# Attention part rewritten and the split of the shared weights taken off GpSimd, in a gated attention and mixture-of-experts kernel

## The chip, the cores and the metric

The kernel runs on one core of a Trainium2 chip. The metric is the device time of one execution in microseconds (us), lower is better. A profiled execution gives the span from the first to the last instruction; its own device time lies a little above the span.

## The reference

`x` is (4, 256, 256), that is 1024 token rows of 256. Two parts follow each other, each added to `x` through a tanh gate.

```python
# attention weights over 256 image positions
kv  = ctx @ W_k.T + b_k                       # (4, 256, 64)
out = einsum('bij,bjd->bid', layernorm(x), kv)
sim = einsum('bid,bjd->bij', out, kv) * 256**-0.5
sim = (sim - mean(sim)) * rsqrt(var(sim) + 1e-6) * ln_gamma + ln_beta
x   = x + tanh(g_xattn) * softmax(sim)
# feed-forward part: a shared block and 8 experts, 2 of them for each token
h   = layernorm(x)
top, idx = top_k(h @ router_w, 2); scores = softmax(top)
shared   = (silu(h @ w_gate) * (h @ w_up)) @ w_down      # width 1024
expert_e = (silu(g) * u) @ w2[e], with g, u = split(h @ w1[e])   # width 512
x   = x + tanh(g_ffn) * (sum over the 2 experts of score * expert + shared)
```

## The kernel before

All five engines run their own instruction list, written out by hand, with semaphores between them. Rows of tokens lie in 8 tiles of 128 partitions (`NT = 8`, halves of `HT = 4`).

**Attention part.** TensorE makes the values `kvc`, the keys `kvT`, the products `oT` and the similarities into PSUM banks. VectorE takes the statistics of `x` and of the similarities, does the inverse roots by a shift and three Newton steps (`rsqrt`, 11 dependent instructions, each waited for by `link`), centres the similarities (`centred`, L457), finds the row maxima (`largest`, L475), ScalarE scales (L804) and takes the exponentials (L809). `attended`, `stats_of`, `norm_variance` and `normed` (L550) give the normalised `h`. TensorE transposes it (`trans_h`), ScalarE and VectorE split it into a high and a low half-precision part (`hT_high`, `hT_low`).

**Shared weights.** The gate and up weights (two arrays of 128 x 2048) are squared on ScalarE for their norm (`shared_square`, L779), scaled on GpSimd (L332), rounded on ScalarE (`shared_high`, L784), and the remainder is taken on GpSimd (L336). The first `up` slot waits for `lows_ready` 2.

**Shared stage.** 24 slots in `SLOTS` (L232): 8 `up` slots (12 matmuls each, L1016 to L1018), 4 `down` slots (16 matmuls of 32-bit, L1030), then again 8 and 4 for the second half of the tokens. ScalarE does a Silu (L842) and VectorE a product (L693) for each `up` slot; VectorE adds each `down` result (L708). Slots are numbered 0 to 23 below.

**Expert weights under it.** The 8 experts' weights come through `stage`, two buffers, into half-precision high and low parts. Expert e takes: DMA `raw1(e)`, `raw2(e)` (L260, L263); ScalarE `sq1` and `sq2` (L759, L764); TensorE `norm1` and `norm2` (L943, L948); VectorE `scale1` and `scale2` (L393 to L395); ScalarE `high1` and `high2` (L769, L774); VectorE `low1` and `low2` (L407, L412). `prepare` puts them into slots counted back from `BASE[e]`: `sq1` at BASE-3, `sq2`, `norm1` and `scale1` at BASE-2, `high1`, `norm2` and `scale2` at BASE-1, `high2`, `low1` and `low2` at BASE. Within a slot every engine does its `up` or `down` work first, and VectorE does `scale1`, `scale2`, `low1`, `low2` in that order, whichever experts they are of. `raw1(e)` waits for `low1` of expert e-2, which frees its buffer. `BASE` is (2, 5, 8, 11, 14, 16, 20, 22).

**Routing.** `top_two`, `pick`, `scores`, `starts`, `slots`, `places`, `loads` and so on, on VectorE, by slot in the table `routing` (L687), with `prefix` and `table` on TensorE.

**Expert stage.** From slot 23's end, 23 blocks of 128 gathered rows: GpSimd gathers (L340), TensorE does `up` and `down` (L1062, L1084, L1087), GpSimd adds the block's rows into the output by an accumulating DMA (L359), each after the one before has landed.

## Time and profile before

| | us |
|---|---|
| median of 3 runs (lowest, highest) | 261.22 (258.68, 262.06) |
| device time of the profiled execution | 261.11 |
| its span | 259.3 |
| busy: TensorE, VectorE, ScalarE, GpSimd | 219.8, 165.5, 131.6, 81.3 |
| first matmul of slot 0 | 52.78 |
| first matmul of the expert stage | 140.07 |
| mean granted TensorE clock | 0.928 of 2.4 GHz |

The engines' busy shares are means over stages with different limits. The times within the span, in us from its start, are what the rows further down use. The last 119 us are the expert stage.

### The profile page before, as it was taken

To read this page: it belongs to the slowest core of one execution; us is meant where nothing else is said; L and a number is where in the kernel's file an instruction comes from. 1 tells how busy PE (TensorE), PEld (TensorE's weight loads), DVE (VectorE), ACT (ScalarE), POOL (GpSimd) and SP (SyncE) were. 2 spreads that over 40 slices of the span, in tenths; PEclk is the share of its full clock that TensorE was granted. 3 is DMA by queue.
4 is the path that set the end of the run, shared out by engine and by line. 5 is a ranking of instruction groups with operands and counts; after the bars stand their busy time and mean duration, and the time that the engine had idled before them with its cause. 6 is when DMAs were issued, how large, how long until landed. Compare 5 with 4: busy or idle time off the path is not lost.

```text
span 259.3 us, 4079 instructions
## 1 busy us (share of the span) xinstructions
PE 219.8 (85%) x1215; PEld 136.9 (53%) x1217; DVE 165.5 (64%) x439; ACT 131.6 (51%) x205; POOL 81.3 (31%) x69
## 2 busy tenths in 40 slices
PE   8983053599898999799899899999999999999940
PEld 2552021365543886344687566657566566566620
DVE  3588999978838899999398354444534544445420
ACT  1228370576838958798861343443444435434320
POOL 5005549000000000005120156465555564652422
PEclk9898559599769999999999999999999999999995
DMA  5799600202423460637800323324324333242231
GB/s 148 267 383 403 220 3 0 81 0 82 153 94 106 147 236 15 228 100 252 274 24 1 100 43 48 76 40 61 61 40 62 61 50 72 40 61 40 23 41 20
DMA packets 17550, 26.93 MB, mean 104 GB/s; under 512 B 2018, under 2 KB 13666, under 8 KB 17538
## 3 DMA queue, kind: packets, MB, share of 16 engines
q1 hardware_dynamic: 13122, 20.74, 23.5%
q0 software_dynamic: 4416, 6.03, 14.0%
q8 instruction: 7, 0.11, 0.2%
q14 instruction: 5, 0.04, 0.0%
HBM read 21.39 MB, written 5.37 MB: 103 GB/s over the span
## 4 chain that ended last, share of the span: by engine, by line
PE 62%; DVE 20%; ACT 6%; DMA 6%; issue 4%; POOLq 1%; DVEq 0%; ACTq 0%
PE bank L1062 20%; PE bank L1084 6%; DMA out_rows<-stage,rows 6%; PE bank L1030 4%; PE bank L1016 4%; PE bank L1018 4%; PE bank L1017 4%; PE bank L889 3%; PE bank L1074 3%; PE bank L1087 3%; ACT w1h L759 3%; PE bank L993 2%; DVE w1l L407 2%; PE bank L910 2%; DVE mid L475 2%
## 5 line engine op out<-in xcount | busy, mean ns | idle before, releaser
L1062 PE MATMUL bank<-w1h,mid 128*128 x184 | 59.2, 379 | 0.2
L340 POOL DMA_INDIRECT mid<-h_rows,rows x23 | 25.4, 1106 | 98.5 <-DVE rows L660 73.8
L359 POOL DMA_INDIRECT out_rows<-stage,rows x23 | 36.5, 1589 | 49.5 <-DVE stage L731 45.9
L721 DVE SCALAR_TENSOR_TENSOR xT_sb<-bank,act_f,sg 128x512 f32<-128x512 f32 x23 | 17.3, 751 | 30.6 <-PE bank L1062 30.6
L1062 PE MATMUL bank<-w1l,mid 128*128 x92 | 34.9, 379 | 0.0
L865 ACT ACTIVATE stage<-bank,y_f 128x256 f32<-128x256 f32 x23 | 10.9, 473 | 45.5 <-PE bank L1087 45.5
L1030 PE MATMUL bank<-wd_sb,early 128*128 128x256 f32 x128 | 29.4, 383 | 0.0
L1062 PEld LDWEIGHTS bank<-w1h,mid 128*128 128x128 f16 x184 | 18.0, 98 | 21.0 <-issue 3.3
L731 DVE SCALAR_TENSOR_TENSOR stage<-bank,y_fl,stage 128x256 f32<-128x256 f32 x23 | 11.1, 484 | 27.8 <-DMA out_rows<-stage,rows 16.3
L857 ACT ACTIVATE sg<-bank,silu_f 128x512 f32<-128x512 f32 x23 | 15.8, 687 | 21.2 <-PE bank L1062 21.2
L889 PE MATMUL bank<-warm 128*128 128x512 bf16 x44 | 14.7, 506 | 13.4 <-ACT mid L809 12.1
L1016 PE MATMUL bank<-hTh,wsh 128*128 128x512 f16 x64 | 25.4, 396 | 0.0
L1018 PE MATMUL bank<-hTh,wsl 128*128 128x512 f16 x64 | 25.3, 395 | 0.0
L1017 PE MATMUL bank<-hTl,wsh 128*128 128x512 f16 x64 | 25.3, 395 | 0.0
L1030 PEld LDWEIGHTS bank<-wd_sb,early 128*128 128x128 f32 x128 | 23.7, 190 | 2.9
L1084 PE MATMUL bank<-w2h,stage 128*128 x92 | 21.4, 273 | 1.5 <-DVE stage L725 1.5
L1084 PE MATMUL bank<-w2l,stage 128*128 x92 | 21.4, 273 | 0.0
L407 DVE SCALAR_TENSOR_TENSOR w1l<-stage,wscale,w1h 128x1024 f16<-128x1024 f32 x16 | 19.8, 1278 | 0.0
L769 ACT ACTIVATE w1h<-stage,wscale 128x2048 f16<-128x2048 f32 x8 | 16.0, 1994 | 1.4 <-DVE wscale L395 1.4
L725 DVE SCALAR_TENSOR_TENSOR stage<-stage,bank 128x512 f16<-128x512 f16 x23 | 15.7, 681 | 1.5 <-ACT stage L861 1.0
L889 PEld LDWEIGHTS bank<-warm 128*128 128x128 bf16 x45 | 5.4, 125 | 20.7 <-ACT mid L809 11.8
L759 ACT ACTIVATE w1h<-stage 128x2048 f16<-128x2048 f32 x8 | 15.2, 1900 | 0.5 <-DMA stage<-in_w 0.5
(187 smaller groups left out, 377.1 us busy)
## 6 DMA issues: line engine op xcount, KB each, us to landing
stage<-in_w SPq DMA_DIRECT2D x24, 512.0 KB, 4.8
xT_sb<-in_xT SPq DMA_DIRECT2D x2, 512.0 KB, 5.2
x_sb<-in_x SPq DMA_DIRECT2D x2, 512.0 KB, 6.2
w1l<-in_wg SPq DMA_DIRECT2D x1, 1024.0 KB, 10.8
w1l<-in_wu SPq DMA_DIRECT2D x1, 1024.0 KB, 12.8
wd_sb<-in_wd SPq DMA_DIRECT2D x1, 1024.0 KB, 13.1
h_rows<-xT_sb SPq DMA_DIRECT2D x2, 512.0 KB, 2.9
out_rows<-x_sb SPq DMA_DIRECT2D x2, 512.0 KB, 5.3
```

Source lines behind the costliest of these rows:

```text
L340: pool.indirect_dma_start(out=xg[b % 3], out_offset=None, in_=h_dram, in_offset=bass.IndirectOffsetOnAxis(ap=rows[:, b:b + 1], axis=0)).th ...
L359: pool.indirect_dma_start(out=out, out_offset=bass.IndirectOffsetOnAxis(ap=rows[:, b:b + 1], axis=0), in_=ysb[b % 3], in_offset=None, comp ...
L407: dve.scalar_tensor_tensor(w1l[:, e, k, :], stage[:, e % 2, k * F2:(k + 1) * F2], wscale[:, 0, e:e + 1], w1h[:, e, k, :], ALU.mult, ALU.su ...
L721: dve.scalar_tensor_tensor(act[:, :], bank[2][:, :], act_f[:, bass.ds(i, 1)], sg, ALU.mult, ALU.mult).then_inc(act_ready, 1)
L759: se.activation(w1h[:, e, :, :].rearrange("p k f -> p (k f)"), stage[:, e % 2, 0:N1], ACT.Square, accum_out=sumsq[:, 0, e:e + 1]).then_inc ...
L889: pe.matmul(bank[b][:, :], warm[:, 0:P], warm[:, :], start=True, stop=True)
L1016: pe.matmul(b[:, :], wh_, hTh[:, k, cols], start=(k == 0), stop=False)
L1017: pe.matmul(b[:, :], wh_, hTl[:, k, cols], start=False, stop=False)
L1018: last = pe.matmul(b[:, :], wl_, hTh[:, k, cols], start=False, stop=(k == KC - 1))
L1030: last = pe.matmul(bank[Y_BANK[n_down % 3]][:, 0:D], saT[:, m, c * P:(c + 1) * P], wd_sb[:, m, :], start=(m == 0), stop=(m == SC - 1))
L1062: last = pe.matmul(bank[(0, 2)[side]][:, :], x_[s][:, k * P:(k + 1) * P], w_[:, bass.ds(e, 1), k, side * F:(side + 1) * F].rearrange("p a ...
L1084: pe.matmul(y[:, 0:D], aTh[:, c * P:(c + 1) * P], w_[:, bass.ds(e, 1), c, :].rearrange("p a d -> p (a d)"), start=(c == 0 and w_ is w2h), ...
```

## The change

- Inputs are laid out on the host by partition: `x`, `xT`, `w1`, `w2`, `wg`, `wu`, `wd` come in as they lie in SBUF; context and key weights come in one DMA, gamma, beta, router weights and gates in one DMA issued by ScalarE. The rows of `h_rows` and of the output lie at p*8 + t instead of t*128 + p. `raw1(e)` is one DMA of 1 MB instead of two of 512 KB, and waits for both halves of `low1(e-2)`.
- The keys are centred (`kmean`), so the similarities have mean zero; the variance of `x` enters as a term added to theirs (`cvar`), and one inverse root per half replaces two. The ScalarE scaling and VectorE `centred` go; `scored` takes their place. For the second half the sum of squares comes from ScalarE. Context, keys and values are done in halves.
- GpSimd does no arithmetic on weights. ScalarE's `shared_high` scales and rounds (in two halves of the columns), VectorE's `shared_low` takes the remainder in four groups of columns.
- Most of the second half's softmax, normalisation and transposes move into slots 0 to 6. `sq1(0)`, before the stage until now, moves into slot 1. `BASE`, the router, prefix, score and routing slots move. The second result of `down` goes to bank 3, which holds the logits, and waits for `dlt_ready`.

```diff
-        SIM_BANK = (0, 1, 5, 7)
-        G_BANK, U_BANK, Y_BANK = (0, 1, 3), (2, 7, 4), (3, 4, 7)
+        SIM_BANK = (0, 1, 3, 6)
+        G_BANK, U_BANK, Y_BANK = (0, 1, 3), (2, 7, 4), (4, 3, 7)
-        BASE = (2, 5, 8, 11, 14, 16, 20, 22)
-        ROUTER_SLOTS = (0, 3)
-        SECOND_HALF_SLOT = 2
-        PREFIX_SLOT = 8
-        SCORE_SLOT = 8
+        BASE = (4, 7, 9, 11, 13, 15, 18, 21)
+        ROUTER_SLOTS = (3, 7)
+        SECOND_HALF_SLOT = 6
+        PREFIX_SLOT = 9
+        SCORE_SLOT = 9
...
             def raw1(e):
-                for k in range(KC):
-                    if e >= 2:
-                        sp.wait_ge(low1_ready, KC * (e - 2) + k + 1)
-                    sp.dma_start(stage[:, e % 2, k * F2:(k + 1) * F2], w1[e, k * P:(k + 1) * P, :]).then_inc(raw1_in[e % 2], 16)
+                if e >= 2:
+                    sp.wait_ge(low1_ready, KC * (e - 1))
+                sp.dma_start(stage[:, e % 2, 0:N1], w1[e]).then_inc(raw1_in[e % 2], 16)
...
-            for m in range(2):
-                pool.wait_ge(scales_ready, m + 1)
-                pool.tensor_tensor(raws[:, m * NS:(m + 1) * NS], raws[:, m * NS:(m + 1) * NS], wide(wscale_s[:, m:m + 1], NS),
-                                   ALU.mult).then_inc(scaleds_ready, 1)
-            for m in range(2):
-                pool.wait_ge(highs_ready, m + 1)
-                pool.tensor_tensor(wsl[:, m, :, :].rearrange("p k f -> p (k f)"), raws[:, m * NS:(m + 1) * NS],
-                                   wsh[:, m, :, :].rearrange("p k f -> p (k f)"), ALU.subtract).then_inc(lows_ready, 1)
...
+            def scored(t):
+                dve.scalar_tensor_tensor(z_sb[:, t, :], sim_of(t), rs[:, t:t + 1], gam_sb, ALU.mult, ALU.mult).then_inc(z_ready, 1)
+            def softmax_in(a, b):
+                scored(a)
+                for t in range(a, b):
+                    if t + 1 < b:
+                        scored(t + 1)
+                    largest(t)
+            def shared_low(g):
+                cols = slice(g * GW, (g + 1) * GW)
+                for m in range(2):
+                    dve.wait_ge(highs_ready, g // 2 * 2 + m + 1)
+                    raw = raws[:, m * NS:(m + 1) * NS].rearrange("p (k f) -> p k f", k=KC)
+                    dve.scalar_tensor_tensor(wsl[:, m, :, cols], raw[:, :, cols], wscale_s[:, m:m + 1], wsh[:, m, :, cols],
+                                             ALU.mult, ALU.subtract).then_inc(lows_ready, 1)
...
+            between = [x_stats(t) for t in range(HT, NT)]
+            rsqrt(rs[:, 0:HT], var[:, 0:HT], 0, HT, between, negative=True)
+            softmax_in(0, HT)
+            x_variance(HT, NT)
+            shared_exponent(0)()
+            settle()
+            shared_scale(0)()
             weights(0, HT)
             for t in range(HT):
                 attended(t)()
+            shared_exponent(1)()
             for t in range(HT):
                 stats_of(t)
...
             normed(0)
-            for t in range(HT, NT):
-                largest(t)()
+            shared_low(0)
             hT_low(0)
-            weights(HT, NT)
-            for t in range(HT, NT):
-                attended(t)()
+            shared_low(1)
+            softmax_in(HT, NT - 2)
...
-            routing = {4: [top_two], 7: [pick], 8: [scores], 9: [starts, slots], 10: [places, score_parts],
+            routing = {8: [top_two, pick], 10: [scores, starts, slots], 11: [places, score_parts],
                        12: [loads, load_parts], 13: [block_experts], 15: [slot_rows], 22: [factors]}
...
+                if s == 0:
+                    softmax_in(NT - 2, NT)
+                if s == 1:
+                    weights(HT, NT)
+                    for t in range(HT, NT):
+                        attended(t)()
+                if s == 2:
+                    shared_low(2)
+                    for t in range(HT, NT):
+                        stats_of(t)
+                    settle()
+                if s == 3:
+                    norm_variance(HT, NT)
+                    rsqrt(rh[:, HT:NT], var[:, HT:NT], HT, NT)
+                    norm_offset(HT, NT)
+                if s == 4:
+                    shared_low(3)
+                    normed(1)
...
             exponentials(0, HT)
-            shared_high(0)
-            shared_high(1)
-            scaled(HT, NT)
+            shared_square(1)
+            for t in range(HT, NT):
+                if t % 2 == 0:
+                    se.wait_ge(sim_done, t // 2 + 1)
+                se.activation(z_sb[:, t, :], sim_of(t), ACT.Square, accum_out=ssim[:, t:t + 1]).then_inc(ssim_ready, 1)
+            for m in range(2):
+                shared_high(m, 0)
...
             hT_high(0)
-            exponentials(HT, NT)
             hT_copy(0)
+            for m in range(2):
+                shared_high(m, 1)
+            exponentials(HT, NT - 2)
...
+                if s == 0:
+                    exponentials(NT - 2, NT)
...
-                    if n_up == 0:
-                        pe.wait_ge(lows_ready, 2)
+                    if hf == 0 and c % 2 == 0:
+                        pe.wait_ge(lows_ready, 2 * (c // 2 + 1))
...
+                    if n_down == 1:
+                        pe.wait_ge(dlt_ready, 1)
```

## Rows read from the trace of the kernel before

**Rows 1.** Busy time by stretch: length, then PE, PEld, DVE, ACT, POOL, clock, DMA, GB/s.
```profile
52.80:140.10 87.30, 82.50 (x423) 53.01 (x422) 71.87 (x206) 64.38 (x76) 6.74 (x4) 0.96 0.39 127
140.10:259.30 119.20, 107.23 (x687) 68.24 (x685) 51.49 (x99) 44.91 (x90) 55.25 (x42) 0.97 0.31 51
```

**Rows 2.** Timeline, attention part: start us, length us, engine, line, operation.
```profile
21.77 3.60 POOL L332 TENSOR_TENSOR w1l<-w1l,wscale_s 128x2048 f32<-128x2048 f32 x1 [17.43 <-DVE wscale_s L423]
21.85 3.53 DVE L388 SCALAR_TENSOR_TENSOR r_y<-r_q,r_y 128x4 f32<-128x4 f32 x1
...
25.81 0.16 DVE L388 SCALAR_TENSOR_TENSOR r_y<-r_q,r_y 128x4 f32<-128x4 f32 x1
26.00 0.16 DVE L386 TENSOR_TENSOR r_p<-r_y 128x4 f32<-128x4 f32 x1
...
29.43 3.81 DVE L475 CUSTOM_DVE_ANT_0 mid<-mid,gambet 128x256 f32<-128x256 f32 x1
...
36.74 8.38 POOL L336 TENSOR_TENSOR wsl<-w1l,wsh 128x2048 f16<-128x2048 f32 x2 [3.78 <-ACT wsh L784]
...
38.94 2.19 DVE L497 TENSOR_SCALAR var<-mvh 128x4 f32<-128x4 f32 x1
41.16 3.98 DVE L383 TENSOR_SCALAR r_y<-var 128x8 int32<-128x8 int32 x1
```

**Rows 3.** Timeline, the way into slot 0 and its length, and a `down` slot.
```profile
15.11 1.99 PE L918 MATMUL bank<-early 64*128 64x256 f32 x8
...
47.64 1.38 DVE L550 TENSOR_SCALAR xT_sb<-x_sb,rh,offh 128x256 f32<-128x256 f32 x4
...
52.78 0.38 PE L1016 MATMUL bank<-hTh,wsh 128*128 128x512 f16 x1
...
55.37 1.85 PE L955 MATMUL bank<-rw_sb,mid 128*128 128x8 f32 x16
...
136.61 3.62 PE L1030 MATMUL bank<-wd_sb,early 128*128 128x256 f32 x16
```

**Rows 4.** Groups by line: count, busy us, mean ns, idle before and releaser.
```profile
L769 ACT ACTIVATE w1h<-stage,wscale 128x2048 f16<-128x2048 f32 x8 | 16.0, 1994 | 1.4 <-DVE wscale L395 1.4
L759 ACT ACTIVATE w1h<-stage 128x2048 f16<-128x2048 f32 x8 | 15.2, 1900 | 0.5 <-DMA stage<-in_w 0.5
L774 ACT ACTIVATE w2h<-stage,wscale 128x1024 f16<-128x1024 f32 x8 | 9.1, 1141 | 3.1 <-DVE wscale L395 3.1
L764 ACT ACTIVATE w2h<-stage 128x1024 f16<-128x1024 f32 x8 | 8.4, 1045 | 0.0
L842 ACT ACTIVATE sg<-bank,up_f 128x512 f32<-128x512 f32 x7 | 4.8, 685 | 5.5 <-PE bank L1018 5.3
L842 ACT ACT_TABLE_LOAD x2 | 2.6, 1283 | 0.0
```

**Rows 5.** Timeline, one turn of a stage buffer, columns as in Rows 2.
```profile
101.10 2.48 DVE L407 SCALAR_TENSOR_TENSOR w1l<-stage,wscale,w1h 128x1024 f16<-128x1024 f32 x2
...
102.41 1.52 SPq L260 DMA_DIRECT2D stage<-in_w  x2
...
108.18 1.91 ACT L759 ACTIVATE w1h<-stage 128x2048 f16<-128x2048 f32 x1
...
110.23 0.38 PE L943 MATMUL bank<-sumsq,ones 128*128 128x1 f32 x2 [0.32 <-ACT w1h L759]
...
112.03 2.47 DVE L407 SCALAR_TENSOR_TENSOR w1l<-stage,wscale,w1h 128x1024 f16<-128x1024 f32 x2
```

**Rows 6.** DMA issues from 66 to 75: count, KB each, median us to landing.
```profile
stage<-in_w SPq DMA_DIRECT2D x3, 512.0 KB, 4.7
```

**Rows 7.** Clock around an idle stretch of TensorE, columns as in Rows 1.
```profile
68.00:69.00 1.00, 0.13 (x2) 0.04 (x1) 1.00 (x1) 1.00 (x3) 0.00 (x0) 0.72 0.93 332
...
75.00:76.00 1.00, 1.00 (x6) 0.38 (x5) 0.41 (x1) 1.00 (x2) 0.00 (x0) 0.87 0.00 0
```

**Rows 8.** DMA issues of the whole page: the accumulating output DMA.
```profile
out_rows<-stage,rows POOLq DMA_INDIRECT x23, 3.8
```

More of the change, by code:

```diff
@@ L3, with gated_attention_moe @@
 from contextlib import ExitStack
-def gated_attention_moe(nc, x, xT, ctxT, wkT, bk, gamma, beta, g_att, g_ffn, rw, w1, w2, wg, wu, wd, out):
+def gated_attention_moe(nc, x, xT, ctx_w, bk, small, w1, w2, wg, wu, wd, out):
     f32 = mybir.dt.float32
@@ L450, in sim_stats @@
+            for t in range(HT):
+                x_stats(t)()
+            settle()
+            x_variance(0, HT)
             def sim_stats(t):
@@ L552, in _, with shared_product @@
             normed(0)
-            for t in range(HT, NT):
-                largest(t)()
+            shared_low(0)
             hT_low(0)
-            weights(HT, NT)
-            for t in range(HT, NT):
-                attended(t)()
-            for t in range(HT, NT):
-                stats_of(t)
-            settle()
+            shared_low(1)
+            softmax_in(HT, NT - 2)
+            def shared_product(hf, c, n):
+                dve.wait_ge(ssilu_ready, n + 1)
+                dve.scalar_tensor_tensor(saT[:, c, :], bank[U_BANK[turn(hf, c)]][:, :], up_f[:, 1:2], sgs[turn(hf, c)],
+                                         ALU.mult, ALU.mult).then_inc(sact_ready, 1)
             def top_two():
@@ new lines, in _, with keys @@
+            se.dma_start(wk_sb[C:C + 1, :], bk).then_inc(bk_in, 16)
+            se.dma_start(params[:, :], small).then_inc(gate_in, 16)
+            def keys(hf):
+                b = hf * 2
+                se.wait_ge(kmean_done, hf + 1)
+                se.activation(kmean[:, b:b + 2], bank[6][0:C, b:b + 2], ACT.Copy).then_inc(kmean_ready, 1)
+                se.wait_ge(kmean_ready, hf + 1)
+                for b in range(b, b + 2):
+                    last = se.activation(kvT_sb[:, b * TB:(b + 1) * TB], bank[(0, 5)[hf]][0:C, (b % 2) * TB:(b % 2 + 1) * TB],
+                                         ACT.Identity, bias=kmean[:, b:b + 1])
+                last.then_inc(kvT_ready, 1)
@@ L806, in exponentials @@
+            rows_out(0)
+            values(1)
+            keys(1)
+            rows_out(1)
+            se.wait_ge(gate_in, 16)
+            se.activation(tanhs[:, :], gates, ACT.Tanh).then_inc(tanh_ready, 1)
+            shared_square(0)
             def exponentials(a, b):
@@ L920, in similarity, with norm_shared @@
                     last.then_inc(sim_done, 1)
-            for b in range(3):
+            pe.wait_ge(ctx_in, 16)
+            values(0)
+            pe.wait_ge(bk_in, 16)
+            pe.wait_ge(ones_row, 1)
+            keys(0)
+            for b in range(2):
                 ctx_rows(b)
+            values(1)
             for t in range(HT):
                 similarity(t)
-            ctx_rows(3)
+            keys(1)
+            for b in range(2, 4):
+                ctx_rows(b)
             for t in range(HT, NT):
                 similarity(t)
-            pe.wait_ge(consts, 1)
-            for m in range(2):
+            def norm_shared(m):
                 pe.wait_ge(sqs_ready, m + 1)
-                if m:
-                    pe.wait_ge(scales_ready, m)
-                pe.matmul(bank[6][:, 2 * E + m:2 * E + m + 1], ones[:, :], sumsq_s[:, m:m + 1], start=True, stop=True).then_inc(norms_done, 1)
+                pe.matmul(bank[2][:, m:m + 1], ones[:, :], sumsq_s[:, m:m + 1], start=True, stop=True).then_inc(norms_done, 1)
             def norm1(e):
                 pe.wait_ge(sq1_ready, e + 1)
-                pe.wait_ge(scales_ready, 2)
                 if e:
                     pe.wait_ge(scale2_ready, e)
+                else:
+                    pe.wait_ge(z_ready, NT)
                 pe.matmul(bank[6][:, e:e + 1], ones[:, :], sumsq[:, 0, e:e + 1], start=True, stop=True).then_inc(norm1_done, 1)
@@ L951, in router @@
                 pe.wait_ge(hT_ready, KC * (hf + 1))
+                pe.wait_ge(z_ready, NT)
                 for t in range(HT):
```

281 lines of the change are left out of this document (135 added, 146 removed).

## The prediction

> **What bounds the kernel now.** I read the busy time by stretch first, then the chain that ended last, then the timelines of the stretches that it names, and last the groups by line for durations. Three stretches must be kept apart.
>
> The expert stage, the last 119.2 us, keeps TensorE busy for 107.2 of them [rows 1]. Its code is the same in both kernels, so it costs the change nothing unless its DMAs slow down.
>
> The shared stage lies between 52.8 and 140.1. TensorE is busy for 82.5 of its 87.3 us [rows 1], but busy includes matmuls at half clock. Counted at full clock the stage's own work is about 78: 16 `up` slots of 2.6, read from slot 0's start to the router's [rows 3], 8 `down` slots of 3.5 to 3.6 [rows 3], and some 8 for router, norms, transposes and tables. The other 9 us are waits and half clock.
>
> In the attention part VectorE sets the time, and it is held up. An inverse-root step of 0.16 us, the next starting 0.2 later, takes 3.53 just while GpSimd multiplies the shared weights; `largest` takes 3.81, and two more small steps 2.19 and 3.98 during GpSimd's subtraction [rows 2]. Less their normal 0.2 to 0.4 each, that is about 12.5 us of pure stall on the path to `normed`, which begins at 47.64 [rows 3].
>
> **The attention part after.** All four stalls go with GpSimd's work. The price on VectorE is `shared_low`: 8 instructions of 512 columns, at 1.24 us for 1024 [rows 5], so 0.62 each, 5.0 in all, 1.3 of it before `hT_low(0)`. The nearest other bound is nothing saved from a split form and 1.28 each if a strided 512 cost as much as 1024. I take 0.62.
>
> Keys, values and context in halves let the second pair of first-half similarities end near 15 instead of 17.1 [rows 3]; the new small pieces (`kmean`, key copies with a bias) cost between nothing and 0.6 us each by ScalarE's 0.69 for 512 columns [rows 4], and lie beside context rows. From 15: two statistics left, aggregation and addition to 16.6; 11 inverse-root steps at 0.2 with the four statistics of `x` in between, 3.2, to 19.9; `softmax_in`, 4 times 0.75, to 22.9; exponents, weights and `attended` to 26.1; `stats_of`, scales and variance to 29; one inverse root, 2.2, and its two followers to 31.4. There `normed` begins, 16.2 earlier than 47.64. ScalarE's squares of the second half end near 28 and wait for nobody. Then `normed` 1.4, `shared_low(0)` 1.3, `hT_low(0)` 1.4, and slot 0 starts near 36.1, against 52.78 [rows 3]: 16.7 us won up to here. GpSimd's queue has only its gathers left. SP issues fewer and larger DMAs, and the two that ScalarE now issues (0.5 us each, as SP's half of the 1.52 for a pair that waits in between [rows 5] bounds it by 0.8) go out while it has nothing else to do.
>
> **The shared stage after, slot by slot.** It takes up what was moved into it. On ScalarE per expert: 1.9, 1.9, 1.05 and 1.05, the spacing of Rows 4's four kinds back to back, 5.9 in all; each `up` slot adds a Silu of 0.6 [rows 4].
>
> Slots 0 to 2. ScalarE has to copy `hT`, do two more `shared_high`, two exponentials, load the Silu table, one Silu (to 41.4), load back for the last two exponentials, load again, Silu 1 (to 46.4), and only then `sq1(0)`, to 48.3. TensorE ends slot 1 at 41.3, waits 0.9 for the product, ends slot 2 at 44.8 and waits 3.6 for `norm1(0)`. Each load is 1.28 [rows 4], and the change has two more than before. The Trainium skill, "ScalarE: Activation LUTs", section "Table sets: the hidden batching unit", says to do all calls of one set together and puts a load at about 2.7 us in its example, which speaks against splitting the exponentials. The trace's load is less than half of that; by the page this point would come 2.8 later than by the row.
>
> A wait of that kind has its second price. Before, after a router and 1 us of idle, the granted clock fell to half (a mean of 0.72 in the microsecond from 68) and came back in the microsecond from 75 [rows 7]. I take 1.5 us of lost work here, between nothing and 3.
>
> Slots 3 to 7. Slot 3 ends at 52.6, router at 54.4, slot 4 at 57.1, slot 5 at 59.7. Silu, `high2(0)` and `sq1(1)` reach 60.8: TensorE waits 1.3. `scale1(1)` on VectorE is behind `shared_low(3)`, `normed(1)`, both lows of expert 0 and a product, until 65.8: it waits 1.4. Slot 7 and the second router end at 70.2; `sq1(2)`, behind `hT_copy` and `high1(1)`, ends at 72.1: 1.9.
>
> Slots 8 to 13: a ring. `scale1` of expert e+1 falls in the same slot as `low1(e)` where BASE rises by 2, and goes first. So `low1(e-1)` frees a buffer, `raw1(e+1)` lands, then `sq1(e+1)`, norm and scale, then `low1(e)`, and again. One such turn before took 10.9 us, `low1` at 101.10 to `low1` at 112.03, with `sq1` and norm between [rows 5]. A turn now: landing of 1 MB, 1.9 + 0.1, norm and scale 0.5, `low1` 2.5. Half the size landed in 4.7 as the median of issues that queue behind each other [rows 6]; in the turn above the second half was issued at about 103.6 and was there by 108.18. I take 4.6, between 3.9 and 6. A turn is then 9.6. Before, BASE rose by 2 only at experts 4 to 5 and 6 to 7; now it does so four times in a row from expert 1. From `low1(1)` (ends 76.0) the next ones end at 85.8, 95.2 and, with the table work, 106.7, while TensorE's slots between need 7.1 (two `down`) or 5.3 (two `up`).
> The Trainium skill, "DMA: Bandwidth & Descriptors", section "Anatomy of one DMA — SWDGE (gpsimd) path", gives a DMA 2.0 us plus its bytes over 436 GB/s. That makes an estimate of 4.4 for 1 MB against my 4.6, and four turns 0.8 shorter; no row here shows a lone 1 MB DMA.
>
> TensorE therefore waits: 3.0 in slot 9 for `dlt_ready` (`top_two` stands behind both lows of expert 1), 2.2 at `norm1(4)`, 3.9 at `norm1(5)`, where a fallen clock adds some 1.3. After the ring: 1.6, 0.8 and 1.1 behind ScalarE at experts 6 and 7. Slot 16 ends near 112, slot 20 starts at 123.5, slot 23 ends at 138.3.
>
> Waits: 0.9 + 3.6 + 1.3 + 1.4 + 1.9 + 3.0 + 2.2 + 3.9 + 1.6 + 0.8 + 1.1 = 21.7; half clock 2.8; work 77.7. The stage is 102.2 us instead of 87.3, 14.9 longer.
>
> **The sum.** -16.7 + 14.9 = -1.8. Span 257.5. The profiled execution before took 261.11 for a span of 259.3, 1.8 outside it, and lies 0.1 below its median of 261.22. So 259.4 for a run like it; I say 259.5.
>
> **The rivals.** (a) *The stage doesn't lengthen that much*: the waits are half of mine, since landings take 3.9 (0.7 less on each of four turns, 2.8), no clock falls (2.8), and each engine runs ahead over the `down` slots. For it: before, with the same expert work, only 9 us were lost. Against it: ScalarE was busy for 64.4 of 87.3 [rows 1], and some 11 us of work (three loads instead of one at its start, squares, highs and exponentials) now lie inside. Waits of 11 and no half clock give 259.5 - 13.5 = 246. Between this and mine lie 250 to 255.
> (b) *Slower, by the output's DMA*: rows of one block now lie 8 KB apart instead of 1. An accumulating DMA lands in 3.8 us [rows 8], is issued after the last has landed and the next block's sum is there (an estimate of 0.5 more for both), and a block takes 107.2 / 23 = 4.65 of TensorE [rows 1]. From a landing 0.35 longer it decides; at 4.7 the 23 blocks cost 0.55 each more, 12.7 us: 272. Nothing in the trace shows such a dependence.
> (c) *Slower, by longer turns*: the 1 MB lands in 6, adding 1.4 to each of four turns and a longer half clock: 259.5 + 5.6 + 2 = 267.
> (d) *The change doesn't do what it says*: VectorE stays slow in the attention part although GpSimd is quiet. The lengths of the four long steps match GpSimd's two operations [rows 2], so I give it next to nothing; it would be 272.
>
> **How the numbers follow.** Mine, between 255 and 264: 0.52. (a), 244 to 255: 0.33. (b) 0.05, (c) 0.08, (d) 0.02. The median of three runs can tell 2% (5.2 us) from no change: faster is below 256.0, slower above 266.4. Faster: all of (a) but a little of its upper end, and a little of mine, 0.34. Slower: (b), (d) and a good half of (c), 0.13. Same: 0.53. Leaving out the lower part of (a), below 250, and (b) and (d) makes 250 to 267.
>
> **What would show it.** VectorE's small steps at 0.2 throughout; slot 0 starting near 36; Silu 0 near 41 and `sq1(0)` ending near 48, with TensorE idle from about 45; distances of 9 to 11 us between the `low1` of experts 1 to 4; slot 9 waiting for VectorE. The expert stage's length should be 119.2. I am wrong if slot 0 starts after 40 (the first part was mis-sized), if `low1(4)` ends before 100 (no ring), or if the expert stage is longer than 121 (rival b).

## The result, and the profile after

The changed kernel takes 263.19 us as the median of 20 runs (260.62 to 270.82), the kernel before 261.24 as the median of 20 (257.40 to 262.55). The ratio is 1.0112, with a 95% interval of 1.0076 to 1.0149: about 2.9 us slower, less than the 2% that were asked about, but surely not faster. The forecast was 259.5, 1.7 below before, with a range of 250 to 267. The range held, the sign did not.

The profiled execution took 261.18, for a span of 259.4 (before: 261.11 and 259.3). It lies 2.0 below the median: its mean granted clock is 0.959, while executions at 0.946 took 263.2 to 264.2. The readings below are of this execution: they explain a span that differs from before's by 0.1, and not the last 2.0 of the median.

Busy time by stretch of the changed kernel, columns as in Rows 1: shared stage, expert stage, and then stretches in the places where the clock fell.

```profile
34.10:140.50 106.40, 86.65 (x423) 54.58 (x422) 79.30 (x230) 71.55 (x87) 4.01 (x4) 0.94 0.29 104
140.50:259.40 118.90, 107.25 (x687) 68.22 (x685) 50.67 (x92) 45.08 (x90) 54.84 (x42) 0.98 0.31 51
46.00:48.00 2.00, 1.84 (x7) 0.88 (x8) 2.00 (x5) 1.73 (x5) 0.00 (x0) 0.71 0.00 0
48.00:50.00 2.00, 2.00 (x6) 0.76 (x5) 2.00 (x6) 0.00 (x0) 0.00 (x0) 0.50 0.00 0
...
72.00:74.00 2.00, 2.00 (x6) 1.59 (x5) 2.00 (x2) 2.00 (x3) 0.00 (x0) 0.50 0.00 0
...
102.00:104.00 2.00, 1.93 (x6) 1.01 (x7) 2.00 (x5) 2.00 (x4) 0.00 (x0) 0.50 0.00 0
104.00:106.00 2.00, 2.00 (x6) 0.72 (x5) 1.97 (x6) 0.67 (x2) 0.00 (x0) 0.50 0.00 0
106.00:108.00 2.00, 2.00 (x11) 0.90 (x10) 2.00 (x3) 0.16 (x1) 0.00 (x0) 0.50 0.28 33
```

Against [rows 1]: the expert stage is as long as before (118.9 and 119.2), so rival (b), the slower output DMA, is out. The shared stage starts 18.7 us earlier and is 19.1 longer. TensorE idles for 106.40 - 86.65 = 19.8 us in it, where before it idled for 4.8, and it runs at 1.2 GHz (0.50) instead of 2.4 in three places: from 46.7 to 50.2, from 70.7 to 74.3 and from 101.3 to 108.3. Before, it did so in one place, that of [rows 7], from 68.5 to 75.2 in finer stretches of the same trace.

VectorE on the way to slot 0, timeline of the changed kernel (start, length, engine, line, operation):

```profile
17.95 0.16 DVE L381 SCALAR_TENSOR_TENSOR rs<-r_q,r_y 128x4 f32<-128x4 f32 x1
18.15 0.88 DVE L459 SCALAR_TENSOR_TENSOR mid<-bank,rs,params 128x256 f32<-128x256 f32 x2
...
26.84 0.17 DVE L375 TENSOR_SCALAR r_y<-var 128x8 int32<-128x8 int32 x1
...
29.32 1.38 DVE L548 TENSOR_SCALAR xT_sb<-x_sb,rh,offh 128x256 f32<-128x256 f32 x4
30.62 1.41 DVE L502 SCALAR_TENSOR_TENSOR wsl<-w1l,wscale_s,wsh 128x512 f16<-128x512 f32 x2
```

The four stalls of [rows 2] are gone: every inverse-root step takes 0.16 or 0.17 (two are shown). `normed` starts at 29.32 instead of 47.64 [rows 3], and slot 0 at 34.09 instead of 52.78. A `shared_low` instruction takes 0.70.

ScalarE in slots 0 to 2, timeline of the changed kernel:

```profile
37.20 1.28 ACT L868 ACT_TABLE_LOAD   x1
38.50 0.69 ACT L868 ACTIVATE sg<-bank,up_f 128x512 f32<-128x512 f32 x1
39.21 1.28 ACT L830 ACT_TABLE_LOAD   x1
...
42.24 1.28 ACT L868 ACT_TABLE_LOAD   x1
43.53 0.69 ACT L868 ACTIVATE params<-bank,up_f 128x512 f32<-128x512 f32 x1
44.12 1.90 ACT L766 ACTIVATE w1h<-stage 128x2048 f16<-128x2048 f32 x1
```

The jam that was forecast is there. ScalarE loads its function tables three times, for Silu, for the last two exponentials and for Silu again, and the squares of expert 0 end at 46.1, 12 us after slot 0. Here is what TensorE, and ScalarE's squares, waited for between 34 and 140 (waits of the changed kernel: us in total, times, longest):

```profile
PE bank L979 <- ACT w1h L766: 15.2, 7, 4.5
ACT w1h L766 <- DMA stage<-in_w: 9.7, 3, 4.2
PE bank L984 <- DVE wscale L391: 2.1, 2, 1.3
PE bank L1074 <- DVE dlt L568: 1.9, 1, 1.9
```

And one turn of the ring, timeline of the changed kernel, to be laid beside [rows 5]:

```profile
92.69 2.47 DVE L403 SCALAR_TENSOR_TENSOR w1l<-stage,wscale,w1h 128x1024 f16<-128x1024 f32 x2
...
95.19 0.33 SPq L264 DMA_DIRECT2D stage<-in_w  x1
...
100.02 1.91 ACT L766 ACTIVATE w1h<-stage 128x2048 f16<-128x2048 f32 x1 [2.22 <-DMA stage<-in_w]
...
102.07 0.59 PE L979 MATMUL bank<-sumsq,ones 128*128 128x1 f32 x2 [4.47 <-ACT w1h L766]
```

One turn goes so: the pair of low parts frees the buffer, the load of 1 MB lands (4.8), the squares follow (1.9), then the norm, for which TensorE idled 4.47 us. The turns of experts 1 to 4 start at 71.89, 82.53, 92.69 and 104.31: 10.6, 10.2 and 11.6 apart.

So the profile reads as forecast place by place, but for the clock. What it can't say is what the stage would do if one of these waits were taken away, and which part of the change made them.

### The profile page after: what moved, and what is told of

It reads as the page before. It is cut to its first block, busy times and chain, and to the rows that moved or that the text cites. A ratio compares the mean times of both kernels' runs of the same rounds, so it can differ in the third digit from the quotient of the medians.

```text
span 259.4 us, 4072 instructions
## 1 busy us (share of the span) xinstructions
PE 220.5 (85%) x1218; PEld 137.2 (53%) x1219; DVE 155.3 (60%) x425; ACT 133.8 (52%) x214; POOL 62.4 (24%) x66
## 4 chain that ended last, share of the span: by engine, by line
PE 59%; DVE 16%; ACT 10%; DMA 9%; issue 3%; POOLq 1%; DVEq 0%; ACTq 0%
PE bank L1106 20%; PE bank L1074 9%; PE bank L1128 6%; DMA out_rows<-stage,rows 6%; DVE w1l L403 4%; DMA stage<-in_w 4%; ACT w1h L766 3%; PE bank L1118 3%; PE bank L1131 3%; PE bank L1058 2%; PE bank L1060 2%; PE bank L1059 2%; PE bank L1030 2%; PE bank L917 2%; DVE early L558 2%
## 5 line engine op out<-in xcount | busy, mean ns | idle before, releaser
L328 POOL DMA_INDIRECT mid<-h_rows,rows x23 | 22.7, 989 | 141.2 <-DVE rows L657 114.5
L347 POOL DMA_INDIRECT out_rows<-stage,rows x23 | 36.1, 1570 | 50.6 <-DVE stage L738 47.6
L1074 PE MATMUL bank<-wd_sb,early 128*128 128x256 f32 x128 | 30.9, 398 | 1.9 <-DVE dlt L568 1.9
L1074 PEld LDWEIGHTS bank<-wd_sb,early 128*128 128x128 f32 x128 | 25.0, 199 | 5.4 <-DVE dlt L568 2.0
L1060 PE MATMUL bank<-hTh,wsl 128*128 128x512 f16 x64 | 26.0, 407 | 0.0
L403 DVE SCALAR_TENSOR_TENSOR w1l<-stage,wscale,w1h 128x1024 f16<-128x1024 f32 x16 | 19.8, 1277 | 0.0
L979 PE MATMUL bank<-sumsq,ones 128*128 128x1 f32 x16 | 3.2, 272 | 15.2 <-ACT w1h L766 15.2
L1118 PE MATMUL bank<-ident,xT_sb 128*128 128x128 f32 x92 | 13.9, 273 | 0.7 <-DVE xT_sb L728 0.7
```

Of the source, the lines that this page charges most:

```text
L328: pool.indirect_dma_start(out=xg[b % 3], out_offset=None, in_=h_dram, in_offset=bass.IndirectOffsetOnAxis(ap=rows[:, b:b + 1], axis=0)).th ...
L347: pool.indirect_dma_start(out=out, out_offset=bass.IndirectOffsetOnAxis(ap=rows[:, b:b + 1], axis=0), in_=ysb[b % 3], in_offset=None, comp ...
L403: dve.scalar_tensor_tensor(w1l[:, e, k, :], stage[:, e % 2, k * F2:(k + 1) * F2], wscale[:, 0, e:e + 1], w1h[:, e, k, :], ALU.mult, ALU.su ...
L1060: last = pe.matmul(b[:, :], wl_, hTh[:, k, cols], start=False, stop=(k == KC - 1))
L1074: last = pe.matmul(bank[Y_BANK[n_down % 3]][:, 0:D], saT[:, m, c * P:(c + 1) * P], wd_sb[:, m, :], start=(m == 0), stop=(m == SC - 1))
L1118: last = pe.transpose(bank[6][:, c * P:(c + 1) * P], act[:, c * P:(c + 1) * P], ident[:, :])
```

## The experiments

Ratios are to the kernel before, measured beside each; the changed kernel is 1.0112. "Less" and "more" are against the changed kernel's 263.19 and by medians, where nothing else is said. By ratios the same difference can come out up to 1 us otherwise.

| run | what | us | ratio, 95% interval |
|---|---|---|---|
| e1 | low parts ahead of scales | 258.72 | 0.9928 (0.9883 to 0.9974) |
| e2 | squares of expert 0 early | 262.07 | 1.0096 (1.0042 to 1.0149) |
| e3 | dummy matmuls | 260.81 | 0.9993 (0.9952 to 1.0033) |
| e4 | exponentials ahead of slot 0 | 258.72 | 0.9937 (0.9894 to 0.9979) |
| e5 | kernel before, GpSimd's passes out | 251.42 | 0.9663 (0.9607 to 0.9720) |
| e6 | changed kernel, GpSimd's passes back | 269.68 | 1.0343 (1.0271 to 1.0415) |
| e7 | raw weights in two DMAs | 263.39 | 1.0134 (1.0071 to 1.0197) |
| e8 | e1, e3 and e4 together | 259.08 | 0.9961 (0.9914 to 1.0007) |
| e9 | bases of before | 265.26 | 1.0142 (1.0083 to 1.0202) |
| e10 | e9 and e4 | 260.21 | 0.9971 (0.9928 to 1.0015) |
| e11 | e10 and e1 | 261.90 | 1.0009 (0.9972 to 1.0047) |
| e12 | whole plan of before | 249.74 | 0.9574 (0.9526 to 0.9622) |
| e13 | second half's attention ahead | 262.75 | 1.0059 (1.0021 to 1.0096) |
| e14 | e12 with the late bases | 261.76 | 1.0011 (0.9969 to 1.0053) |

**e1: the ring's order.**

```diff
-                prepare(s, (2, scale1_of), (1, scale2_of), (0, low1_of), (0, low2_of))
+                prepare(s, (0, low1_of), (2, scale1_of), (1, scale2_of), (0, low2_of))
```

> The changed kernel with one order turned round on VectorE: in a slot, low1 of expert e goes before scale1 of expert e+1. Ring theory: low1 no longer waits for the norm of the next expert's weights, so raw1(4) and raw1(5) are issued up to 5 us earlier, ScalarE's 9.7 us of waiting for the DMA nearly vanish, and TensorE's waits at norm1(4) and norm1(5) (2.5 and 4.5 us) shrink by half or more; scale1 comes 2.4 later, which gives some back. 4 to 6 us less than the changed kernel, a ratio near 0.99 to the kernel before. Rival (ScalarE's load bounds the stage, whatever the order): less than 1.5 us.

It measured 4.5 us less by the medians, 4.8 by the ratios, as expected. The order in which `scale1` of the next expert stands ahead of `low1` costs the changed kernel that much.

**e2: squares of expert 0 ahead of slot 0.**

```diff
+            sq1_of(0)
+            sq2_of(0)
             hT_high(0)
...
-                prepare(s, (1, high1_of), (0, high2_of), (3, sq1_of), (2, sq2_of))
+                prepare(s, (1, high1_of), (0, high2_of), (3, lambda e: e and sq1_of(e)), (2, lambda e: e and sq2_of(e)))
```

> The changed kernel with sq1(0) and sq2(0) put back ahead of the stage, into ScalarE's idle 4.2 us before the first transposes. TensorE's wait of 3.7 us at norm1(0) goes. Theory: norm2(0) in the next slot then waits for scale1(0), which stands on VectorE behind the second half's weights, sums and statistics until about 50.4, so that only about 2 us are won there; the half clock in slot 3 (1.9 us) goes or hides under that wait. 2 to 3 us less. Rival (that wait and the half clock are all there is): 5.6 us less.

It measured 1.1 less, 0.4 by the ratios, within the interval nothing. The wait of slot 2 is gone, but slot 3 waits 2.15 for its product behind the table loads instead. The first low part of expert 0 starts 1.5 us earlier, that of expert 3 no earlier (92.77 against 92.69). A wait taken out of the start was paid again in the ring. A miss for my theory.

**e3: dummy matmuls at the ends of slots 2, 7 and 13**, 36 in all, into a bank that nobody uses at that time. They do no useful work.

```diff
+                if s == 2:
+                    pe.wait_ge(hT_ready, KC)
+                    warm_up(14, 5)
...
+                if s == 7:
+                    warm_up(6, 5)
+                if s == 13:
+                    pe.wait_ge(load_ready, 1)
+                    warm_up(16, 5)
```

> The changed kernel with dummy matmuls on TensorE in three of its waits (14 at the end of slot 2, 6 of slot 7, 16 of slot 13), which keep its clock up and nothing else. Theory: slots 3 and 14 at full clock win 1.9 and 2.6 us, slot 8's 1.6 is hidden behind the wait for VectorE's dlt; a part of the rest is taken by other engines: 3 to 4.5 us less, the granted clock from 0.945 to above 0.97. Rival (half clock lies beside waits for others and costs nothing): within 1 us.

It measured 2.4 less, 3.1 by the ratios. The busy time from 40 to 140, first of the changed kernel:

```profile
40.00:140.00 100.00, 80.82 (x395) 52.01 (x396) 76.21 (x221) 65.70 (x78) 4.01 (x4) 0.93 0.31 111
```

and then of the kernel with the dummy matmuls:

```profile
40.00:140.00 100.00, 87.49 (x440) 55.14 (x443) 77.45 (x224) 66.79 (x79) 4.02 (x4) 0.97 0.31 112
```

The granted clock rises from 0.93 to 0.97: with TensorE kept busy through its waits, about half of the clock's loss is gone, though it does no more useful work. The three falls are gone, but there are two others, from 92 and from 112.5. Each comes within 2 us of the end of an untreated wait for ScalarE's squares, of 2.62 and 2.15. A wait that is left can take the clock down in its turn.

**e4: all exponentials ahead of slot 0.**

```diff
-            softmax_in(HT, NT - 2)
+            softmax_in(HT, NT)
...
-            exponentials(HT, NT - 2)
+            exponentials(HT, NT)
```

(their twins in slot 0 go on both engines.)

> The changed kernel with all four exponentials of the second half ahead of slot 0, so two table loads fewer (2 x 1.28). Theory: Silu 0 comes 1 us later, Silu 1 2.5 earlier, and sq1(0), norm1(0), scale1(0) and all behind them 2.5 earlier: 2.5 to 4 us less. Rival (VectorE's 1.5 us more before slot 0 delays as much as the loads cost): within 1 us.

It measured 4.5 less, a little more than the 2.5 to 4 of the theory: two table loads of 1.28 and the wait between them are out of the ring's start. The first low part of expert 0 starts at 56.31 instead of 59.40, and the expert stage at 137.64 instead of 140.48, which is 2.8; the rest of the 4.5 is in no trace.

**e5 and e6: GpSimd's passes alone.** e5 takes them out of the kernel before, gives their work to ScalarE and VectorE, and leaves everything else:

```diff
-                pool.tensor_tensor(raws[:, m * NS:(m + 1) * NS], raws[:, m * NS:(m + 1) * NS], wide(wscale_s[:, m:m + 1], NS),
-                                   ALU.mult).then_inc(scaleds_ready, 1)
...
-                pool.tensor_tensor(wsl[:, m, :, :].rearrange("p k f -> p (k f)"), raws[:, m * NS:(m + 1) * NS],
-                                   wsh[:, m, :, :].rearrange("p k f -> p (k f)"), ALU.subtract).then_inc(lows_ready, 1)
...
+                if s in (0, 1, 3):
+                    shared_low((0, 1, None, 2)[s] + 1)
```

e6 puts them back into the changed kernel, where ScalarE and VectorE lose that work again.

> The kernel before with one thing changed: GpSimd's four weight passes are gone. ScalarE makes the high parts out of the raw weights with its scale, and VectorE makes the low parts by one scaled subtraction, in four column groups (one ahead of slot 0, one each in slots 0, 1 and 3). The attention part, the order of the stage and the place of the expert weights' ring stay as before. Stalls theory: the four stalls of VectorE, 3.53, 3.81, 8.38 and 3.98 us, go, and about 1.4 us of new work per group comes to VectorE, 1.4 of it ahead of slot 0. Slot 0 then starts 10 to 15 us before 52.8. If the stage behind it kept its 87.3 us the time would fall by 10 or more. My theory from the changed kernel (the expert ring holds the stage: it needs about 86 us from the first low part of expert 0 to the last, wherever slot 0 starts) says that the earlier start is kept only as far as the ring starts earlier with it; the ring here starts with slot 1 as before, so it goes forward with slot 0: 6 to 12 us less (ratio 0.955 to 0.977). Rival, the shared stage is limited by something that does not move (table loads, clock, waits for low parts): within 3 us of before.

> The changed kernel with GpSimd's scaling and subtraction put back (same column halves, ScalarE then waits for the scaled weights; VectorE's four groups of low parts are gone). This is the change without its headline. Theory (GpSimd's passes stop VectorE's small steps): the stalls of 3.5 to 4 us on VectorE's steps of 0.16 us are back, slot 0 starts 6 to 12 us later than the 34.1 of the changed kernel; since the stage behind it is stretched by the ring and not by VectorE, part of it is given back: 3 to 9 us slower than the changed kernel, ratio to before 1.02 to 1.045. Rival (GpSimd is worth nothing, since the ring alone sets the end): the same as the changed kernel, 1.005 to 1.015.

Both came out as the first theory said. (The ring's 86 us in the expectation of e5 are 71 in the changed kernel's trace, 59.40 to 130.53.) e5 is 8.8 us faster than before by its ratio: slot 0 starts 10.7 us earlier, at 42.08, and the expert stage starts 9.0 earlier, at 131.06. e6 is 6.5 more (6.0 by the ratios). Its VectorE, timeline of the attention part:

```profile
21.80 3.53 DVE L488 TENSOR_SCALAR einv<-einv,tanhs 128x4 f32<-128x4 f32 x1
...
28.99 3.32 DVE L502 TENSOR_SCALAR var<-mvh 128x4 f32<-128x4 f32 x1
32.34 2.04 DVE L545 SCALAR_TENSOR_TENSOR var<-ssim,cvar 128x4 f32<-128x4 f32 x1
34.42 2.05 DVE L386 TENSOR_SCALAR r_y<-var 128x8 int32<-128x8 int32 x1
```

and its GpSimd in the same stretch:

```profile
21.70 3.60 POOL L329 TENSOR_TENSOR w1l<-w1l,wscale_s 128x2048 f32<-128x2048 f32 x1 [17.33 <-DVE wscale_s L430]
28.68 3.60 POOL L329 TENSOR_TENSOR w1l<-w1l,wscale_s 128x2048 f32<-128x2048 f32 x1 [3.38 <-DVE wscale_s L430]
32.24 4.20 POOL L336 TENSOR_TENSOR wsl<-w1l,wsh 128x1024 f16<-128x1024 f32 x2
```

Each VectorE step that runs beside a GpSimd operation here ends with it (the last row groups two of 2.1 us each). So the part of the change that its name tells is worth about 9 us in one kernel and 6.5 in the other. What makes the changed kernel slower must be in the rest: against e5 it starts slot 0 another 8.0 us earlier, and is 11.8 us slower.

**e7: the load in halves.**

```diff
-                if e >= 2:
-                    sp.wait_ge(low1_ready, KC * (e - 1))
-                sp.dma_start(stage[:, e % 2, 0:N1], w1[e]).then_inc(raw1_in[e % 2], 16)
+                for k in range(KC):
+                    if e >= 2:
+                        sp.wait_ge(low1_ready, KC * (e - 2) + k + 1)
+                    sp.dma_start(stage[:, e % 2, k * F2:(k + 1) * F2], w1[e][:, k * F2:(k + 1) * F2]).then_inc(raw1_in[e % 2], 16)
```

> The changed kernel with the load of an expert's first weights as two DMAs of 512 KB again, each let go when its half of the staging buffer is read (as before), and not one of 1 MB let go at the end of the second low part. Ring theory: the first half starts about 0.7 us earlier and both have landed 1 to 1.5 us earlier than the one of 1 MB (4.8 us from issue), and ScalarE's waits for that load in the turns of experts 2, 3 and 4 (4.24, 3.24, 2.22 us) shrink by about that each; 2 to 4 us less than the changed kernel, ratio 0.997 to 1.004. Rival (two DMAs on one queue land no earlier than one): no difference, 1.007 to 1.015.

No difference (1.0134 against 1.0112): the rival was right. The timeline shows the first of the two DMAs issued 1.2 us earlier:

```profile
73.15 1.52 SPq L265 DMA_DIRECT2D stage<-in_w  x2
75.54 0.33 SPq L268 DMA_DIRECT2D stage<-in_w  x1
79.66 1.91 ACT L767 ACTIVATE w1h<-stage 128x2048 f16<-128x2048 f32 x1 [4.86 <-DMA stage<-in_w]
```

where the changed kernel has

```profile
74.39 0.33 SPq L264 DMA_DIRECT2D stage<-in_w  x1
75.59 0.33 SPq L267 DMA_DIRECT2D stage<-in_w  x1
...
79.09 1.91 ACT L766 ACTIVATE w1h<-stage 128x2048 f16<-128x2048 f32 x1 [4.24 <-DMA stage<-in_w]
```

The squares start 6.5 us after the first issue instead of 4.7, so nothing is won. The second of the pair was let go only at 74.3, when the one of 1 MB was (74.39); why it landed later than that one is not shown.

**e8: three winners together.** The edits are those of e1, e3 and e4.

> The changed kernel with three edits that each won alone: VectorE takes the first low part of expert e ahead of the scales of its slot (alone 4.8 us less than the changed kernel), the exponentials of the last two tiles stand ahead of slot 0 (4.6 less), and dummy matmuls at the ends of slots 2, 7 and 13 keep the clock up (3.1 less). Dummy matmuls do nothing to the output. If they take away different waits they add up: 11 to 13 us less, ratio 0.962 to 0.970. If they compete for the same thing (each shortens the ring's turn, and the next limit is TensorE's own 78 us of work plus its other waits): 6 to 9 us less, ratio 0.977 to 0.990. I expect the second, about 0.98.

0.9961 (4.1 less), no better than e1 or e4 alone; even the cautious 0.977 to 0.990 was too good. The turns of the ring become 12.2, 7.5, 12.8, 11.6 and 7.3 us long: a turn that is quicker is followed by one that waits for the slot in which its squares or scales stand.

At this point I took the ring as the law of the stage: in seven of the eight traces of e1 to e8, and in the two kernels', it took 69 to 72 us from the first low part of expert 0 to expert 7's (74 in e7). The next three runs were made to test it.

**e9, e10, e11: start the ring two slots earlier.**

```diff
-        BASE = (4, 7, 9, 11, 13, 15, 18, 21)
+        BASE = (2, 5, 8, 11, 14, 16, 20, 22)
```

with the early squares of e2; e10 adds e4, e11 adds e1 to that.

> The changed kernel with the places of the expert ring of the kernel before: bases (2, 5, 8, 11, 14, 16, 20, 22) for (4, 7, 9, 11, 13, 15, 18, 21), and the squares of expert 0 ahead of slot 0 (they can no longer stand in slot 1). Ring theory, from six traces: the first low part of expert 0 to the last expert's takes 69 to 72 us whatever the rest does, and the span ends 125 us after the last low part where the last base is 22 (before; before without GpSimd) and 129 where it is 21. The changed kernel starts the first low part 25.3 us after slot 0, the kernel before 12.6. Here it should start about 13 to 16 us after slot 0's 34 (late exponentials and table loads still stand in the way), at 47 to 50 rather than 59.4: 8 to 12 us less than the changed kernel, ratio 0.965 to 0.98. Rival (TensorE's waits and half clock stretch the stage whatever the ring does): within 3 us of the changed kernel, ratio 1.0 to 1.02.

> The same, and all exponentials and their input stand ahead of slot 0 (alone 4.6 us less than the changed kernel). Two table loads of 1.28 us and a wait fall out of slots 0 and 1, where the ring now starts. Ring theory: the first low part 13 us after slot 0, at 47 to 48; 10 to 14 us less than the changed kernel, ratio 0.955 to 0.972. Rival, the ring no longer binds once it starts two slots earlier: no better than the run with the ring alone.

> The same again, and VectorE takes the first low part of a turn ahead of the scales of its slot (alone 4.8 us less than the changed kernel). Where the ring is the limit, each turn's load is let go earlier: 1 to 4 us less than the run without it, ratio 0.945 to 0.968. Rival: with the turns three slots apart the low part waits for nothing, and the order only delays the next scale: 0 to 2 us more.

All three missed, and my theory fell. e9 came out as its rival said (2.1 more), and e11 too: the order that won 4.5 in e1 costs 1.7 here, against e10. Against e4, which has the same exponentials, e10's early bases lose 1.5. In e10 the first low part starts at 49.17, 10 us earlier than in the changed kernel, and expert 7's at 133.56: 84 us and not 71. TensorE's waits have only changed their name. Waits of e10, between 33 and 145:

```profile
ACT w1h L774 <- DVE wscale L391: 11.6, 4, 3.9
PE bank L982 <- DVE wscale L391: 10.9, 3, 4.7
...
PE bank L977 <- ACT w1h L764: 5.1, 2, 4.2
PE bank L1072 <- DVE dlt L568: 2.3, 1, 2.3
```

Now it is VectorE's scales that come late. At 56.83 TensorE has waited 4.7 for a scale of expert 1, which stands behind the second half's variance and inverse root (53.4 to 56.3). The first low part of expert 3 (95.17) starts 18 us after that of expert 2 (77.16): between them VectorE does `top_two` and `pick` (81.1 to 84.0) and `scores`, `starts` and `slots` (90.9 to 95.1), and waits 2.4 and 2.9 for norms. At 103.61 TensorE has waited 4.6 for a scale behind `places` and `score_parts`. So the bases are tied to the places of the routing steps, and these to the place of the second half's attention steps: before, all of these stood earlier.

**e12, e13, e14: the plan as a whole, and its parts.** e12 gives the changed kernel the whole plan of before. The rewritten attention arithmetic and the split without GpSimd stay.

```diff
-        BASE = (4, 7, 9, 11, 13, 15, 18, 21)
-        ROUTER_SLOTS = (3, 7)
-        SECOND_HALF_SLOT = 6
+        BASE = (2, 5, 8, 11, 14, 16, 20, 22)
+        ROUTER_SLOTS = (0, 3)
+        SECOND_HALF_SLOT = 2
...
-            softmax_in(HT, NT - 2)
+            softmax_in(HT, NT)
+            weights(HT, NT)
+            for t in range(HT, NT):
+                attended(t)()
+            for t in range(HT, NT):
+                stats_of(t)
+            settle()
...
-            routing = {8: [top_two, pick], 10: [scores, starts, slots], 11: [places, score_parts],
+            routing = {4: [top_two], 7: [pick], 8: [scores], 9: [starts, slots], 10: [places, score_parts],
```

e13 keeps only the second half's steps and the squares of expert 0 ahead of slot 0 and takes the places of the changed kernel; e14 is e12 with `BASE` of the changed kernel.

> The changed kernel with the whole plan of the stage of the kernel before: the second half's exponentials, weights, attended rows and statistics stand ahead of slot 0 on VectorE and ScalarE, its variance and normed rows in slot 0, its transposes in slot 2, the routers in slots 0 and 3, the routing steps from slot 4, bases (2, 5, 8, 11, 14, 16, 20, 22), squares of expert 0 ahead of slot 0, third and fourth group of low parts in slots 1 and 3. The rewritten attention part and the split weights without GpSimd stay. Plan theory: in the plan of before, the expert stage starts 76 us after the low part of the second half's transposed rows (64.2 and 140.1 before; 55.2 and 131.1 without GpSimd). Here that low part should come at 48 to 52, so the expert stage starts at 124 to 128: 9 to 15 us less than the changed kernel, ratio 0.94 to 0.965. Rival (once slot 0 starts this early TensorE's work of 78 us and what feeds it need about 105 us in any order): 257 to 262, ratio 0.985 to 1.005.

> The same kernel as the one with the whole plan of before, but with the places of the changed kernel for bases, routers, second transposes and routing: only the second half's attention steps are moved ahead of slot 0. If it is their place among the slots of VectorE that costs, this wins most of what the whole plan wins (250 to 255, ratio 0.955 to 0.975). If it is the late places (routers in slots 3 and 7, routing from slot 8, bases from 4), which the late attention steps force, it wins little or loses: 258 to 264, ratio 0.985 to 1.01. I expect the second.

> The kernel with the whole plan of before (249.7 us), but with the expert bases of the changed kernel, (4, 7, 9, 11, 13, 15, 18, 21). Attention ahead of slot 0, routers in slots 0 and 3 and routing from slot 4 stay. If the late bases alone cost (expert 0 starts two slots later, then turns two slots apart that TensorE waits through): 257 to 262, near the changed kernel, and TensorE waits again 10 us or more for ScalarE's squares. If the early routers and routing are what wins and the bases little: 249 to 253. The runs so far have the bases of before with late routers (260.2) and late bases with late routers (262.75), so either can be the one that matters; I expect the first, 257.

e12 measured 249.74: 13.5 less than the changed kernel, 4.3% under the kernel before, and the fastest of all (e5's 251.42 comes next). Between the two profiled executions it is 10.7. Its busy time by stretch, shared stage and expert stage:

```profile
34.10:129.40 95.30, 85.50 (x422) 53.54 (x421) 78.24 (x224) 66.71 (x81) 6.74 (x4) 0.93 0.33 116
129.40:248.70 119.30, 107.33 (x687) 68.19 (x685) 51.60 (x99) 45.07 (x90) 54.83 (x42) 0.98 0.30 51
```

Slot 0 starts as early as in the changed kernel (33.82), the clock is no better (0.93), and TensorE idles for 9.8 us instead of 19.8. Its waits:

```profile
PE bank L979 <- DVE wscale L391: 5.3, 2, 3.9
...
PE bank L974 <- ACT w1h L761: 3.5, 4, 1.1
```

The low part of the second half's rows starts at 54.65, a little later than I had expected (48 to 52), and the expert stage 74.8 us later: the plan theory, 76, held.

e13 measured 262.75, as good as nothing (0.4 less), as expected. Since e4, whose exponentials it has too, won 4.5, the rest of what it moves ahead of slot 0 loses some 4 with the late places. e14 measured 261.76, 12.0 more than e12, for the bases alone. Its waits:

```profile
PE bank L974 <- ACT w1h L761: 12.8, 6, 5.9
ACT w1h L761 <- DMA stage<-in_w: 11.5, 3, 5.2
```

the changed kernel's picture again. So neither the early bases without the early routing (e10: 260.21, 3.0 less) nor the early routing without the early bases (e14, 1.4 less) win much. Both together, with the attention steps ahead, win 13.5.

The traces give the reason. With bases two slots apart, a turn of 10 to 12 us (load, squares, norm, scale, low parts) stands against two slots in which TensorE has 5.3 to 7.1 of work, four times in a row. With bases three slots apart (8 to 11 us of work) it nearly fits, and e12 still idles 9.8 us. e10 shows that it fits only if VectorE's routing and second-half steps are not in its way. The bases of before with the attention steps ahead and only the routing late were not run, so these two are not told apart.

## Why the prediction was right and wrong

**The start: right, 2.0 too careful.** Slot 0 was forecast 16.7 us earlier and came 18.7 earlier. The inverse-root steps, `softmax_in` (0.74 per tile) and the order were as priced. The two microseconds were won before the first inverse root: I had it start at 16.6, it started at 14.64. The statistics of the similarities were aggregated at 14.03 already, so the matmuls that they wait for ended before the 15 that I took. `shared_low` measured 0.70, not 0.62. That the four stalls go with GpSimd was shown three times: in the changed kernel, in e5, and by their return in e6.

**ScalarE's jam at slots 0 to 2: right.** Silu 0 at 38.50 and the end of `sq1(0)` at 46.1 stand as far behind slot 0 as forecast (41 and 48.3 for a slot 0 at 36.1). TensorE waited 3.37 at `norm1(0)`, forecast 3.6. A table load took 1.28. The Trainium skill, "ScalarE: Activation LUTs", section "Table sets: the hidden batching unit", says about 2.7, which no run here shows; its rule to keep one set's calls together is borne out by e4, which won 4.5 us by taking out two loads and the wait between them.

**The ring: right.** The low parts of experts 2, 3 and 4 were to end at 85.8, 95.2 and 106.7; they ended at 85.0, 95.2 and 106.8. The ring entered 1.6 us earlier and its turns were longer, 10.6 and 10.2 for 9.8 and 9.4. The 1 MB landed in 4.8, where I took 4.6, not in the 6 of rival (c). By the Trainium skill, "DMA: Bandwidth & Descriptors", section "Anatomy of one DMA — SWDGE (gpsimd) path", the estimate was 4.4, but that section is about DMAs that GpSimd issues, and SyncE issues this one. The trace is 0.4 above the estimate.

**Waits: right, place by place.** Forecast 21.7, measured 19.8 of idle TensorE. `norm1(5)` was 4.5 for 3.9, slot 9's `dlt` 1.9 for 3.0.

**Half clock: the step that failed.** I allowed "half clock 2.8", 1.5 for a fall at slot 2 and 1.3 for one at `norm1(5)`. The clock fell three times. The first fall came 0.6 us after a wait of 3.37. The second came behind the second half's router, 16 matmuls of 128x8, and a wait of 1.52. The third came within the wait of 4.47.

In slot 3 eight matmuls start 0.43 us apart instead of 0.216, slot 8 takes 5.39 for its 16 matmuls instead of 3.62, and the norm and slot 14 take 5.5 together instead of 2.8. That makes 1.7 + 1.8 + 2.7 = 6.2 us lost. The mean granted clock of the stage, 0.94, gives nearly the same, 106.4 x 0.06 = 6.4. Two falls cost more than I allowed, and the one in slot 8 I had not priced at all.

[rows 7] could have told both. It shows a fall behind a router and 1 us of idle at almost the same time. In that fall TensorE worked 6.1 us at half clock (69.1 to 75.2), so 3.0 us were lost in it, twice the 1.5 that I took. The term was 3.4 too small; without these 3.4 the profiled span would be near 256, an estimate that leaves out what other engines would take back. e3 shows that this loss is real: 3.1 us by the ratios came back for matmuls that do nothing, with about half of the loss gone.

**The stage's own work: too small, the second mis-sized term.** 106.4 - 19.8 - 6.2 leaves 80.4, for a forecast of 77.7. The same sum for before gives 87.3 - 4.8 - 87.3 x 0.04 = 79.0 [rows 1], so about half of the 2.7 lay in [rows 1] already: I added up slots rather than taking the busy time less its half clock. Where the other 1.4 lie is open.

**The sum.** 77.7 + 21.7 + 2.8 = 102.2 against 80.4 + 19.8 + 6.2 = 106.4. The start (-18.7), the shared stage (+19.1) and the expert stage (-0.3) together make a span equal to before's within 0.1, where I had -1.8. The missed 1.9 are 3.4 of half clock and 2.7 of work, less 1.9 of waits, 2.0 of the start and 0.3 of the expert stage. That the errors partly cancel is luck. The last 2.0 us, from the profiled 261.18 to the median of 263.19, are in no row of this profile; what makes them is not shown.

**Rivals.** (a), half the waits and no half clock, did not happen: 19.8 us of waits and 6.2 of half clock against its 11 and none. e12 shows what it would have taken: 9.8 us of idle and 249.7 us, inside (a)'s 244 to 255. (c) and (d) are out by the 4.8 of the load and the steps of 0.16. I had priced the ring, but I did not see that its cost came from the plan and not from the moved work: in the plan of before, late bases alone cost 12.0 (e14 against e12), more than the 9 that the stalls were worth.

## What to carry to other kernels

A start won ahead of a pipelined stage is only worth what the stage's plan can use: write down for every look-ahead chain (load, squares, norm, scale, low part) its own length, and put its places about that far apart in slots of the engine that must not wait, before moving other work among them. Edits that each win a few microseconds on one ring need not add, and a chain that ends on time in six traces is no law: start it earlier once before building on it. Price the clock at each wait, the short one behind small matmuls too (here 1.52 behind a router), and not as one lump.

## What the runs showed that was not expected

- Two DMAs of 512 KB into one buffer, the first issued 1.2 us earlier, were there 0.6 us later than one of 1 MB (79.66 against 79.09): 6.5 us after the first issue, against 4.7.
- VectorE's smallest steps (128x4 and 128x8, f32 or int32), 0.16 or 0.17 alone, last as long as the GpSimd operation beside them: in e6 3.53 under one of 3.60, 2.04 and 2.05 under two of 2.1 each. A step that starts 0.3 later than the GpSimd operation takes the rest of it, 3.32 of 3.60.
- Keeping TensorE busy in three waits (e3) took away three falls of its clock, and two came in other places.
- In e12 TensorE's clock in the shared stage is as low as in the changed kernel (0.93 and 0.94). Of the 10.7 us between the two profiled executions, 10.0 are idle time of TensorE.
